# Shared-expert blocks placed between the one-hot dispatch products

**Profile.** One profiled execution on the slowest core, in us unless ns is written; L12 is line 12 of the kernel. 1 busy time (PEld: TensorE's weight loads), 2 busy tenths in 40 slices (PEclk: granted clock), 3 DMA queues, 4 the chain that ended last, 5 costly groups with the idle time before them and its releaser, 6 DMA issues.

```text
span 466.7 us, 9859 instructions
## 1 busy us (share of the span) xinstructions
PE 418.9 (90%) x2989; PEld 307.9 (66%) x2990; DVE 276.9 (59%) x836; ACT 203.4 (44%) x415; POOL 217.5 (47%) x278
## 2 busy tenths in 40 slices
PE   7799999999999999999999989997498997697660
PEld 5688888888888888888887734443245465475530
DVE  5886767676767676767653118999995243223220
ACT  3664657575757575757563465433312101010000
POOL 4754545454545454545431044548664404554522
PEclk9899999999999999999999999999599898767795
DMA  7416301010101010101011007112010336766631
GB/s 205 118 37 200 87 18 27 16 26 16 26 16 26 16 26 16 26 16 26 17 27 19 24 34 198 43 38 73 17 45 1 102 122 153 184 124 174 138 35 22
DMA packets 46197, 29.58 MB, mean 63 GB/s; under 512 B 25440, under 2 KB 43152, under 8 KB 46176
## 3 DMA queue, kind: packets, MB, share of 16 engines
q1 hardware_dynamic: 43104, 25.12, 19.4%
q0 software_dynamic: 3072, 4.20, 5.6%
HBM read 18.81 MB, written 10.49 MB: 63 GB/s over the span
## 4 chain that ended last, share of the span: by engine, by line
PE 63%; DVE 17%; DMA 13%; issue 4%; ACT 1%; SPq 0%; POOL 0%; POOLq 0%; ACTq 0%; DVEq 0%
PE PS L670 14%; DMA out<-YE,idx 13%; PE PS L732 9%; PE PS L734 7%; PE PS L750 7%; PE PS L701 4%; PE PS L761 3%; PE PS L661 3%; PE PS L715 3%; DVE OBV L1151 2%; PE PS L685 2%; PE PS L817 2%; PE PS L816 2%; DVE OA L1141 1%; PE PS L662 1%
## 5 line engine op out<-in xcount | busy, mean ns | idle before, releaser
L670 PE MATMUL PS<-QKT,KBD 64*128 64x128 f32 x512 | 73.9, 285 | 0.0
L670 PEld LDWEIGHTS PS<-QKT,KBD 64*128 64x128 f32 x512 | 61.7, 187 | 8.3 <-issue 6.1
L366 POOL TENSOR_TENSOR XH<-XH,zero 128x128 f32<-128x128 f32 x64 | 33.4, 541 | 69.8 <-ACT XH L499 67.3
L732 PE MATMUL PS<-PT,VBD 128*32 128x128 f32 x512 | 64.7, 279 | 0.0
L734 PE MATMUL PS<-PT,attc 128*32 128x128 f32 x512 | 64.0, 273 | 0.0
L959 DVE TENSOR_TENSOR X<-X,PS 128x256 f32 (+1 forms) x32 | 13.5, 421 | 69.2 <-PE PS L750 69.2
L377 POOL TENSOR_TENSOR rstd<-var_in,neghalf 128x3 f32<-128x3 f32 (+2 forms) x40 | 30.7, 768 | 49.0 <-DVE negmean L994 27.6
L1029 DVE TENSOR_REDUCE MX<-PS 128x16 bf16<-128x1024 f32 x32 | 39.2, 1224 | 22.3 <-PE PS L715 22.2
L469 POOL DMA_INDIRECT out<-YE,idx x16 | 25.3, 1581 | 51.7 <-DMA out<-YE,idx 28.9
L761 PE MATMUL PS<-ZT,WS 128*112 128x512 f32 (+1 forms) x96 | 45.2, 615 | 0.0
L387 POOL TENSOR_TENSOR QKT<-rp 128x384 f32<-128x384 f32 x32 | 31.9, 998 | 20.6 <-PE PS L701 20.6
(11 more groups left out here) (161 smaller groups left out, 818.1 us busy)
## 6 DMA issues: line engine op xcount, KB each, us to landing
W<-w SPq DMA_DIRECT2D x16, 352.0 KB, 3.4
z_rows<-Z SPq DMA_DIRECT2D x32, 128.0 KB, 1.7
out<-OUTB SPq DMA_DIRECT2D x16, 256.0 KB, 2.2
VBD<-ctx SPq DMA_DIRECT2D x128, 8.0 KB, 2.0
X<-x SPq DMA_DIRECT2D x1, 2048.0 KB, 10.9
W<-w SPq DMA_DIRECT2D x16, 112.0 KB, 3.3
X<-x SPq DMA_DIRECT2D x1, 1024.0 KB, 6.1
W<-w SPq DMA_DIRECT2D x16, 64.0 KB, 3.7
```

Of the source, the lines that this page charges most:

```text
L366: pool.tensor_tensor(hs[:, :, 1 - h, :], xs[:, :, h, :], zero[:, :].unsqueeze(1).to_broadcast([P, 16, 8]), ALU.add).then_inc(swap_done, 1)
L670: pe.matmul(sc_ps[nh][:, col:col + P], KBD[rows, q, b, gp * P:(gp + 1) * P], QKT[rows, q, 0:NL, b * S:(b + 1) * S], start=(b == 0 and gp = ...
L732: pe.matmul(pv_ps[r0:r0 + 32, b * P:(b + 1) * P], VBD[:, q, b, gp, :, :].rearrange("p a b -> p (a b)"), probs, start=True, stop=True)
```

**Timings so far.**

| | before |
|---|---|
| median of 3 runs | 467.21 us (466.28 to 468.97) |
| span of the profiled execution | 466.7 us (its own time) |
| TensorE matmul busy | 418.9 us (90%) |
| VectorE busy | 276.9 us (59%) |
| ScalarE busy | 203.4 us (44%) |
| GpSimd busy | 217.5 us (47%) |
| chain that ended last, share of the indirect additions to `out` | 13% |

**Computes.**

```python
logits = xt @ gate_w.T                      # 16 experts
scores = sqrt(softplus(logits))
_, idx = top_k(scores + gate_b, 2)          # two experts for each token
pos = rank of the token among those of its expert; valid = pos < 128
buf = zeros((16, 128, 256)).at[e, posc].add(x_pairs)
h = silu(buf @ W1.T) * (buf @ W3.T);  out = h @ W2.T        # each expert
y = out[e, posc] * weight                   # added back to its tokens
shared = (silu(xt @ Ws1.T) * (xt @ Ws3.T)) @ Ws2.T          # every token
return x + y + shared
```

**Modification.** On TensorE the down projection of block 4 and the gate and up products of block 6 come ahead of the first dispatch product, the down projection of block 5 ahead of the second, and the gate and up products of block 7 ahead of the third; `lists` directly follows the last dispatch product. ScalarE and GpSimd take their parts of those blocks in the matching order. No instruction is added or taken away.

```diff
 GpSimd
             block_h(4, 0)
             block_res(3, False)
+            block_h(5, 1)
             tile_codes(0)
-            block_h(5, 1)
+            block_res(4, False)
+            block_h(BLOCKS - 2, 0)
             tile_codes(1)
-            block_res(4, False)
             tile_codes(2)
             tile_codes(3)
...
-            block_h(BLOCKS - 2, 0)
             pool.wait_ge(lists_done, 2)
 ScalarE
             block_dn(3)
+            block_silu(5, 1)
+            block_dn(4)
             pos_codes(0)
-            block_silu(5, 1)
+            block_silu(BLOCKS - 2, 0)
             pos_codes(1)
-            block_dn(4)
             pos_codes(2)
+            block_silu(BLOCKS - 1, 1)
             pos_codes(3)
-            block_silu(BLOCKS - 2, 0)
-            block_silu(BLOCKS - 1, 1)
 TensorE
             block_gu(5)
+            block_down(4, 0)
+            block_gu(6)
             dispatch(0)
-            block_down(4, 0)
+            block_down(5, 1)
             dispatch(1)
-            block_gu(6)
+            block_gu(7)
             dispatch(2)
             dispatch(3)
-            block_down(5, 1)
             lists()
-            block_gu(7)
```

**Outcome.** Slower: a run takes 1.4% more time than it did.

The changed kernel is slower: 472.95 us median of 13 runs (469.28 to 475.70), beside 466.34 us for the kernel before (median of 13 runs on the same chips, 463.45 to 469.84). The ratio is 1.0137, with a 95% interval of 1.0103 to 1.0172: a loss of 1.4%, small but clear of the noise.

The account below looks back on a forecast made before the run. The path to the first of sixteen serial indirect additions was taken to bound the kernel; 2.6 us gained at the gather less 2.2 us for the clock, about 0.4 us gained, gave 466.8 us, range 463.8 to 470.0.

Parts of the forecast that it names:

- What sets the end: Tail of the kernel: sixteen indirect additions in series, released at 384.99 us by the last block's store; some 81 us follow regardless.
- the 9.03 us wait ahead of the first dispatch product: TensorE: filling this wait gains nothing directly, as VectorE's codes, ended at 353.6 us, set the last dispatch product.
- The last dispatch product at 354.2 us, 0.6 us late: TensorE: block 7's four activations (2.2 us) precede the last `pos_codes` (1.1 us), so it starts about 0.6 us later.
- The gain of 2.6 us at the gather: Lists copied near 360.9 us, not 361.84; TensorE resumes with gathered rows near 366.0 us instead of 368.6, 2.6 us earlier.
- The price of the clock, 2.2 us: Down projection of block 6: loses about 2.2 us to a lowered clock after TensorE idles most of 356 to 366 us.
- The sum of gain and price, 0.4 us faster: Whole kernel: 2.6 us earlier at the gather less 2.2 us for the clock, about 0.4 us gained.
- The losing case: Codes delay last dispatch 3 us more, clock stays low through block 7: about 471 us; slower by over 0.5%, chance 0.22.

**Why the prediction was wrong.**

The forecast was 466.8 us, no change, and the time was 472.95 us against 466.34. The main cause is TensorE's low clock behind an idle stretch that nothing covers any more. Behind it the down projection of block 6 took 9.05 us in place of 4.92. With eight throw-away products in that stretch and all else as changed, it took 4.92 us again, and the kernel 467.64 us beside 467.44 for the kernel before.

- **What sets the end was right.** The sixteen indirect additions run in series (in the kernel before twelve of them waited for the one before to land, 28.9 us in all), 75.7 us from the first start to the last (74.9 before), and the first one starts when the last block is stored. Its start moved from 384.99 to 390.98 us, which is 6.0 of the 6.8 us by which the last addition came later in the profiled executions.
- **That the 9.03 us wait ahead of the first dispatch product was no path was right.** The wait is gone, and the last dispatch product starts no sooner, since the codes set it. The first dispatch product did not start at 334.7 us, when the filling work was done, but at 335.72, when its own codes were.
- **The last dispatch product at 354.2 us, 0.6 us late, was too early by 2.7 us.** It started at 356.87, and counted from VectorE's shift of the slot numbers, which stands ahead of all that was edited, it came 3.6 us later than before. The step foresaw ScalarE's activations of block 7 ahead of its last codes. It left out two things. VectorE's codes get slower beside the work that GpSimd now does earlier, on blocks 4, 5 and 6, and end 1.9 us later: two casts took 1.37 us each instead of 0.43 beside the product of block 5, and three multiplications of codes took 4.73 us beside the product of block 6, where they took 3.63 with that product moved behind GpSimd's codes. And the second dispatch product ran at the low clock, 3.96 us where it took 2.35 before, which pushed those activations back by 1.6 us: in the run with five throw-away products behind the first expert's transposes it took 2.35 us, and the last dispatch product started 1.6 us sooner (29.89 against 31.50 us from that shift). The 3.63 us were taken with GpSimd's multiplication of its own codes beside them, the 4.73 us with the product of block 6 there as well.
- **The gain of 2.6 us at the gather, from lists that no longer wait behind the down projection of block 5, was right in mechanism, and the late last dispatch product took all of it.** From that product to the transposes it was 11.7 us, before 14.9; but the lists were copied at 364.18 us, not 360.9, and the transposes started at 368.60 us, before at 368.57. The 4.5 us from a gather to its transpose, read from the sixth gather of the kernel before, was 3.9 us for the first one here (364.74 to 368.60). With ScalarE's last codes put ahead of the activations of block 7 and GpSimd's product of block 6 behind its last codes, they came 2.3 us earlier than before, counted from the same shift, and the kernel still took 472.34 us beside 467.44 for the kernel before.
- **The price of the clock, 2.2 us, is the term that failed.** It was 6.0 us: from the transposes to the first addition 22.38 us in place of 16.42. The 2.2 us came from the first dispatch product behind the 9.03 us wait, which took 4.45 us at the low clock where later ones took 2.35, a loss of 2.1 us, and after which the clock was back within a microsecond. In the changed kernel it was at 0.50 through all 9.05 us of the down projection of block 6, the first expert's products behind it (2.69 instead of 1.54 us) and at the start of block 7's down projection too, some 13 us in all from 368.60 us on. It had already cost 0.8 us ahead of the transposes, in the lists (1.88 us instead of 1.06). With five 512-wide products put right behind a gap of the same length, in one run, the clock was back in 2 to 4 us. TensorE was busy for all of the 12 us from 369 to 381 us and the clock stayed at 0.50, so a busy engine alone did not bring it back here.
- **The sum of gain and price, 0.4 us faster,** thus became 0.4 us later at the transposes and 6.0 us behind them, counted from the same shift.

The range ended at 470.0 us. The losing case was named, with codes late by 3 us more and a clock that stays low through block 7, at about 471 us, but as the less likely one. That is close to what happened: the low clock ended at the start of the down projection of block 7.

What is not settled: why the down projection holds the low clock where the 512-wide products end it. Both differ in width, in rows and in stationary operands, and no run varied these one at a time. It may bear on this that in the kernel before the clock fell under a busy TensorE, 8 us behind its last wait: behind the last dispatch product, the down projection of block 5 and the lists. So it is also open whether down projections in the idle stretch would have done what the 512-wide products did.

**What to carry to other kernels.**

Work that looks free to move may be the cover of a wait elsewhere. The products of block 7 behind the lists hid a gather, and they also took the low clock upon themselves: they ran in 7.08 us in place of 5.31, and the products on the path behind them had the full clock. Before filling one gap with it, ask what the place it leaves will look like, and price the low clock by the products that will follow there, not by those that followed another gap. Where nothing useful is left to stand in a gap, throw-away products can be worth trying: eight 512-wide ones brought the ratio from 1.0137 to 1.0016 here, over 5 us.

**What was not expected of the hardware.**

- The clock stayed at 0.50 for about 13 us under products that kept TensorE busy without a gap (368.60 to 381.8 us). In the kernel before it came back about 5 us after the first dispatch product began, behind a wait of 9.03 us, and in the run with 512-wide products behind the changed kernel's gap it came back 2 to 4 us after these began.
- The clock fell behind small waits, and once with TensorE busy for 8 us before it. In the changed kernel TensorE waited only 1.85 and 1.47 us, ahead of the first dispatch product and behind the down projection of block 5, and the second dispatch product took 3.96 us. Of the four other runs with the same order on TensorE up to there, two took 4.02 us, and one, with the same waits, 2.35 us; the fourth, with ScalarE's last codes and GpSimd's codes put ahead of work on blocks 7 and 6, had no second wait and took 2.35 us. In the kernel before the clock was at 0.50 from 362 to 365 us, though TensorE had been busy since 353.64.
- Two casts on VectorE took 1.37 us each beside a multiplication on GpSimd, and 0.43 us each where GpSimd was idle.
- The gathered rows came 3.9 us after the first gather began (364.74 to 368.60), and the same again in the run just named without a second wait (361.70 to 365.60). With nothing to cover it, TensorE waited 4.46 and 4.50 us for them.
